# Two key tiles in each block of value matmuls, the router's product turned round, and a new table of places

### What does this kernel compute?

```python
x = x + attention(layernorm(x))            # x: (16, 512, 256) float32, 16 heads of 16, softmax over 512 keys
h = layernorm(x)
scores = (einsum("btd,ed->bte", h, router_w) + router_b) / temp   # 8 experts
gates  = sinkhorn(scores)                  # 3 rounds, per batch
topk_vals, topk_idx = top_k(gates, 2)
topk_gates = topk_vals / (sum(topk_vals) + 1e-8)
# each token goes to its two experts: (relu(h wg) * (h wp)) wo, 256 -> 512 -> 256
x = x + sum(gathered * topk_gates)
```

### Which lines change?

Values are weighed for two key tiles at once (units 2 and 10 of each sixteen, instead of 2, 6, 10 and 14); `prob` gets two more slots, which lie in the half of `wup` that is loaded only after the last value matmul. The router's product has the weights stationary, 8 of 32 columns filled, in four column strips, in the unit of such a block; VectorE transposes the result in blocks of 32 and scales it two units later. MISC, the places of layer norm, of the turns and of the early routing groups' steps are new.

```diff
@@ -29,23 +29,23 @@
 
 
 MISC = [
-    ("max_rows", 3, "act", "prev", (3,)),
+    ("max_rows", 3, "act", "prev", (5,)),
     ("q_proj", 1, "act", "cur", (0, 1, 3, 4)),
-    ("xn_cols", 0, "act", "routed", (6,)),
-    ("xn_cols", 1, "act", "routed", (7,)),
-    ("router", 0, "dve", "routed", (10, 11)),
-    ("k_proj", 1, "act", "cur", (12, 13, 15, 16)),
-    ("v_proj", 0, "dve", "cur", (22, 23, 24, 26)),
+    ("xn_cols", 0, "act", "routed", (7,)),
+    ("xn_cols", 1, "act", "routed", (8,)),
+    ("router", 0, "dve", "routed", (10,)),
+    ("k_proj", 1, "act", "cur", (13, 14, 15, 16)),
+    ("v_proj", 0, "dve", "cur", (21, 22, 23, 25)),
     ("max_rows", 0, "act", "cur", (25,)),
-    ("v_proj", 1, "dve", "cur", (30, 31, 32, 34)),
+    ("v_proj", 1, "dve", "cur", (29, 30, 31, 36)),
     ("x_cols", 0, "act", "next", (36,)),
-    ("x_cols", 1, "act", "next", (38,)),
-    ("max_rows", 1, "act", "cur", (39,)),
-    ("q_proj", 0, "act", "next", (40, 41, 42, 43)),
+    ("max_rows", 1, "act", "cur", (38,)),
+    ("x_cols", 1, "act", "next", (39,)),
+    ("q_proj", 0, "act", "next", (41, 43, 44, 45)),
     ("k_proj", 0, "act", "next", (46, 47, 48, 49)),
     ("max_rows", 2, "act", "cur", (53,)),
-    ("att_out", 0, "dve", "prev", (54, 55, 56, 57)),
-    ("att_out", 1, "dve", "prev", (58, 59, 60, 61)),
+    ("att_out", 0, "dve", "prev", (52, 53, 54, 55)),
+    ("att_out", 1, "dve", "prev", (56, 57, 60, 61)),
 ]
 
 
@@ -111,6 +111,7 @@
 
 
 DVE_UNIT, DVE_ROUTE, DVE_LATE = 1.11, 0.35, 0.75
+POOL_UNITS = (1, 4, 5, 6, 7, 8, 9, 18, 19, 20, 45, 46, 47, 51, 52, 53)
 
 
 def dve_work():
@@ -125,11 +126,11 @@
         if present(b, "cur"):
             for s in range(UNITS_A_BATCH):
                 work[at + s] += 0.62
-        for who, some in (("prev", (3, 6, 10, 19, 22, 36, 39, 43)), ("cur", (51, 54))):
+        for who, some in (("prev", (4, 11, 13, 20, 23, 37, 40, 44)), ("cur", (52, 56))):
             for s in some:
                 if present(b, who):
                     work[at + s] += 0.62
-        for who, some in (("next", {5: 0.7, 7: 0.7, 9: 0.4, 18: 0.7, 21: 0.7}), ("prev", {59: 0.7, 63: 0.7}),
+        for who, some in (("next", {5: 0.7, 7: 0.7, 9: 0.4, 24: 0.7, 28: 0.7}), ("prev", {59: 0.7, 63: 0.7}),
                           ("routed", {0: 0.4, 2: 1.6})):
             for s, us in some.items():
                 if present(b, who):
@@ -164,7 +165,8 @@
                 if ROUTE_EVACS[name] == "dve":
                     work[u + 1] += DVE_ROUTE
             if eng == "dve":
-                while late(u) + max(0.0, work[u] + DVE_ROUTE - DVE_UNIT) > DVE_LATE:
+                while (late(u) + max(0.0, work[u] + DVE_ROUTE - DVE_UNIT) > DVE_LATE
+                       or n < EARLY_GROUP and u % UNITS_A_BATCH in POOL_UNITS):
                     u += 1
                 work[u] += DVE_ROUTE
             at[eng].setdefault(u, []).append((n, name, it))
...
@@ -357,6 +360,7 @@
         zrow = sb("zrow", [P, E], F32)
 
         wup = sb("wup", [P, RING, 2, KT, FF], F32)
+        prob_odd = wup[:, RING // 2:, :, :, :].rearrange("p r a k n -> p r (a k n)").rearrange("p r (j n) -> p r j n", j=GH)
         wos = sb("wos", [P, NE * FT, E], F32)
 
         gs = xc
...
 
             return rounds * (METAS // RING) + r // RING
 
+        def prob_of(t):
+
+            return prob[:, t, :, :] if t < 2 else prob_odd[:, t - 2, :, :]
+
         def wait_job(eng, key):
             eng.wait_ge(job_full[bank_of(key)], filled(key))
 
@@ -553,13 +563,13 @@
                     for t in range(TT):
                         last = nc.tensor.transpose(o[:, t * P:(t + 1) * P], xn[:, t, arg * P:(arg + 1) * P], ident[:, :])
                 elif name == "router":
-                    if piece == 0:
-                        for k in range(KT):
-                            wait_emptied(pe, ("xn_cols", k, b))
-                    for t in range(2 * piece, 2 * piece + 2):
-                        for k in range(KT):
-                            last = mm(o[:, t * NE:(t + 1) * NE], xnc[:, k, t * P:(t + 1) * P], rwT[:, k, :],
-                                      k == 0, k == KT - 1)
+                    for k in range(KT):
+                        wait_emptied(pe, ("xn_cols", k, b))
+                    for k in range(KT):
+                        blocks = xnc[:, k, :].rearrange("p (t j r) -> p j t r", t=TT, j=4)
+                        for j in range(4):
+                            last = mm(o[32 * j:32 * j + 32, 0:P].rearrange("p (t r) -> p t r", t=TT), rwT[:, k, :],
+                                      blocks[:, j, :, :], k == 0, k == KT - 1)
                 if piece == pieces - 1:
                     last.then_inc(job_full[bank], 1)
 
@@ -619,16 +629,17 @@
                 wait(pe, exp_done, n - 1)
                 mm(s2[:, u % 2, :], kst[0:SROWS, h, t * P:(t + 1) * P], qst[0:SROWS, h, :]).then_inc(s2_full, 1)
 
-            def weigh_values(b, g, t):
-
-                pe.wait_ge(exp_done, b * UNITS + g * STEP + GH * (t + 1))
-                if t == 0:
+            def weigh_values(b, g, pair):
+
+                pe.wait_ge(exp_done, b * UNITS + g * STEP + 2 * GH * (pair + 1))
+                if pair == 0:
                     wait(pe, o_read, b * GROUPS + g)
-                if g == 0 and t % 2 == 0:
-                    wait_emptied(pe, ("v_proj", t // 2, b))
-                for j in range(GH):
-                    last = mm(pv[32 * j:32 * j + 32, :], vau[:, t, GH * g + j, :], prob[:, t % 2, j, :],
-                              t == 0, t == TT - 1)
+                if g == 0:
+                    wait_emptied(pe, ("v_proj", pair, b))
+                for t in (2 * pair, 2 * pair + 1):
+                    for j in range(GH):
+                        last = mm(pv[32 * j:32 * j + 32, :], vau[:, t, GH * g + j, :], prob_of(t)[:, j, :],
+                                  t == 0, t == TT - 1)
                 last.then_inc(pv_part, 1)
 
             psum_g, psum_p = (s1[:, 0, :], s1[:, 1, :]), (s2[:, 0, :], s2[:, 1, :])
@@ -718,9 +729,9 @@
                         if do2:
                             score_keys(b2, g2, s)
                         if s == 2 and do3:
-                            weigh_values(b3, g3, TT - 1)
-                        if s in (6, 10, 14) and do2:
-                            weigh_values(b2, g2, (s - 6) // 4)
+                            weigh_values(b3, g3, 1)
+                        if s == 10 and do2:
+                            weigh_values(b2, g2, 0)
                         for n, name, it in ROUTE_AT["pe"].get(UNITS * b + at, ()):
                             route(n, name, it)
                         for name, arg, _, who, places in MISC:
...
@@ -878,10 +890,10 @@
                 n = b * UNITS + g * STEP + u
                 t = u // GH
                 act.wait_ge(s2_full, n + 1)
-                if u % GH == 0:
-
-                    wait(act, pv_part, (b * GROUPS + g) * TT + t - 1)
-                nc.scalar.activation(prob[:, t % 2, u % GH, :], s2[:, u % 2, :], ACT.Exp).then_inc(exp_done, 1)
+                if u % (2 * GH) == 0:
+
+                    wait(act, pv_part, (b * GROUPS + g - 1) * 2 + t // 2 + 1)
+                nc.scalar.activation(prob_of(t)[:, u % GH, :], s2[:, u % 2, :], ACT.Exp).then_inc(exp_done, 1)
 
             def route(n, name, it):
                 _, count, nt, half = group_of(n)
@@ -1011,7 +1023,7 @@
                 wait_job(dve, key)
                 if name == "v_proj":
 
-                    wait(dve, pv_part, ((b - 1) * GROUPS + GROUPS - 1) * TT + 2 * arg + 2)
+                    wait(dve, pv_part, ((b - 1) * GROUPS + GROUPS - 1) * 2 + arg + 1)
                     last = nc.vector.tensor_tensor(
                         vau[:, 2 * arg:2 * arg + 2, :, 0:D],
                         src.rearrange("p (t h d) -> p t h d", t=2, h=H),
@@ -1023,13 +1035,18 @@
                                                    src.rearrange("p (t e) -> p t e", t=2),
                                                    xres[:, 2 * arg:2 * arg + 2, :], ALU.add)
                 elif name == "router":
-                    n = routed_in(b - 2)
-                    first, _, _, half = group_of(n)
-                    t0 = (b - 2 - first) * TT
-                    last = nc.vector.scalar_tensor_tensor(
-                        out=sc[:, half, t0:t0 + TT, :], in0=src[:, 0:TT * NE].rearrange("p (t n) -> p t n", t=TT),
-                        scalar=tinv[:, 0:1], in1=per_expert(rbt[:, :], TT), op0=ALU.mult, op1=ALU.add)
+                    wait(dve, logits_set, b - 2)
+                    last = nc.vector.transpose(logits[:, :, :].rearrange("p t n -> p (t n)"), src[:, 0:TT * 32])
                 last.then_inc(job_read[bank], 1)
+
+            def scale_logits(b):
+                n = routed_in(b - 2)
+                first, _, _, half = group_of(n)
+                t0 = (b - 2 - first) * TT
+                wait_emptied(dve, ("router", 0, b))
+                nc.vector.scalar_tensor_tensor(
```

(32 more changed lines are left out.)

### What does the profiler show before the change?

One profiled execution on the slowest core, in us unless ns is written; L12 is line 12 of the kernel. 1 busy time (PEld: TensorE's weight loads), 2 busy tenths in 40 slices (PEclk: granted clock), 3 DMA queues, 4 the chain that ended last, 5 costly groups with the idle time before them and its releaser, 6 DMA issues.

```text
span 1989.1 us, 29782 instructions
## 1 busy us (share of the span) xinstructions
PE 1893.1 (95%) x9758; PEld 1176.6 (59%) x9759; DVE 1114.4 (56%) x2216; ACT 853.7 (43%) x1576; POOL 816.2 (41%) x962
## 2 busy tenths in 40 slices
PE   4899999999999999999999989999999999999996
PEld 2334444444444444444444338888888888888885
DVE  4688878887787887887888932223111111111111
ACT  2566666666566666566666651111111111111110
POOL 2123322322235532244532553444676444454442
PEclk8999999999899999999999999999999999999998
DMA  3312222222222221222221226555786565555552
GB/s 87 79 52 93 81 68 94 80 76 77 75 76 77 89 83 60 86 80 66 91 78 60 84 63 199 149 131 151 133 156 140 151 154 131 156 137 148 157 134 27
DMA packets 197483, 204.26 MB, mean 103 GB/s; under 512 B 49961, under 2 KB 156449, under 8 KB 197345
## 3 DMA queue, kind: packets, MB, share of 16 engines
q1 hardware_dynamic: 165184, 164.74, 26.1%
q0 software_dynamic: 31360, 37.38, 12.0%
q10 hardware_dynamic: 800, 0.39, 0.1%
HBM read 115.37 MB, written 35.82 MB: 76 GB/s over the span
## 4 chain that ended last, share of the span: by engine, by line
PE 79%; DVE 8%; ACT 3%; issue 3%; DMA 2%; POOL 2%; SPq 1%; ACTq 0%; DVEq 0%; POOLq 0%
PE s L654 25%; PE s L494 17%; PE misc L494 13%; PE pv L667 12%; PE pv L494 9%; DVE mx L1270 4%; PE s L644 2%; ACT prob L884 1%; DVE stats L994 1%; ACT qk L817 1%; DVE xn L1004 1%; PE misc L544 1%; DVE att L1253 1%; POOL rstd L1432 1%; ACT parts L817 1%
## 5 line engine op out<-in xcount | busy, mean ns | idle before, releaser
L1270 DVE TENSOR_REDUCE mx<-s 128x1 f32<-128x512 f32 x1024 | 678.1, 682 | 192.2 <-PE s L494 185.4
L884 ACT ACTIVATE prob<-s 128x512 f32<-128x512 f32 x1024 | 594.9, 598 | 422.8 <-PE s L494 420.9
L494 PE MATMUL s<-stacks 101*128 101x512 bf16 (+1 forms) x2048 | 598.1, 385 | 51.0 <-DVE mx L1270 22.0
L654 PE MATMUL s<-xin,wup 128*128 128x256 f32 x2272 | 507.0, 380 | 2.7 <-DMA wup<-in_L_ffn_wp 2.7
L654 PEld LDWEIGHTS s<-xin,wup 128*128 128x128 f32 x2272 | 431.9, 191 | 62.8 <-issue 4.2
L494 PEld LDWEIGHTS s<-stacks 101*128 101x128 bf16 (+1 forms) x2048 | 184.5, 99 | 323.7 <-DVE mx L1270 110.1
L1518 POOL DMA_INDIRECT out<-prob,meta x142 | 225.9, 1591 | 344.6 <-DVE prob L1285 261.2
L916 ACT ACTIVATE xc<-s 128x512 f32<-128x512 f32 x142 | 84.8, 597 | 530.1 <-PE s L654 530.1
L1278 DVE TENSOR_TENSOR qk<-xc,s 128x512 f32<-128x512 f32 x142 | 97.7, 688 | 370.4 <-PE s L654 370.4
L494 PE MATMUL pv<-prob,vau 128*32 128x512 f32 x2048 | 274.4, 608 | 11.9 <-ACT prob L884 9.3
L667 PE MATMUL pv<-wos,qk 128*128 x1136 | 258.5, 380 | 0.9 <-DVE qk L1278 0.9
(11 more groups left out here) (174 smaller groups left out, 1363.4 us busy)
## 6 DMA issues: line engine op xcount, KB each, us to landing
stacks<-parts SPq DMA_DIRECT2D x762, 64.0 KB
wup<-in_L_ffn_wg SPq DMA_DIRECT2D x71, 512.0 KB, 4.6
wup<-in_L_ffn_wp SPq DMA_DIRECT2D x71, 512.0 KB, 5.6
xin<-in_L_attn_x SPq DMA_DIRECT2D x16, 512.0 KB, 4.0
xres<-in_L_attn_x SPq DMA_DIRECT2D x16, 512.0 KB, 3.9
xn_scratch<-xn SPq DMA_DIRECT2D x16, 512.0 KB, 3.1
out<-xres SPq DMA_DIRECT2D x16, 512.0 KB, 4.1
wos<-in_L_ffn_wo SPq DMA_DIRECT2D x16, 256.0 KB, 2.7
```

The source lines that it names most:

```text
L494: return nc.tensor.matmul(o, l, r, start=start, stop=stop)
L654: last = nc.tensor.matmul(o[half][:, part * TILE:(part + 1) * TILE], wup[:, r % RING, which, k, (2 * half + part) * P:(2 * half + part + 1 ...
L884: nc.scalar.activation(prob[:, t % 2, u % GH, :], s2[:, u % 2, :], ACT.Exp).then_inc(exp_done, 1)
L1270: nc.vector.tensor_reduce(mx[:, g % 2, s % TT, s // TT:s // TT + 1], s1[:, s1_bank(g * STEP + s), :], AX_X, ALU.max)\
```

### How fast was the old version?

| | us |
|---|---|
| median of three | 1990.51 |
| lowest, highest | 1988.39, 1994.77 |
| profiled execution | 1990.84 |
| its span in the profile | 1989.1 |
| TensorE busy in the span | 1893.1 (95%) |
| VectorE busy | 1114.4 (56%) |
| ScalarE busy | 853.7 (43%) |
| GpSimd busy | 816.2 (41%) |

### Faster or slower?

The edit saved 1.2% of the run time.

| | before | changed |
|---|---|---|
| median, us | 1992.64 (1988.39 to 1999.37, 4 runs) | 1968.72 (1965.07 to 1973.41, 4 runs) |
| ratio to before | | 0.9878, 95% interval 0.9842 to 0.9914 |
| profiled execution, its span, us | 1990.84, 1989.1 | 1968.44, 1966.7 |

What follows compares the result with a forecast made beforehand. The prediction took TensorE to set the time in attention: 1990.5 us less 48 saved (32 pairs, 16 router) plus 19 given back makes 1961.5, forecast as 1962 us, range 1943 to 1985.

Steps and rivals of the forecast that it cites:

- TensorE sets the time in attention: In attention TensorE is busy 432.27 of 447 us, so work taken off it comes off the end, as far as VectorE keeps up.
- 86% busy: VectorE in attention, already 82% busy, would be 86% busy, while it empties its three banks and idles behind pairs.
- The router, forecast 16 us: Router's piece, 0.81 us twice a batch, turned round beside a pair needs about 0.6 us in all: 1.0 us saved sixteen times.
- The pairs, forecast 32 us: Value matmuls: a second tile in the same block saves one narrow-wide change, 0.25 us for each of 128 pairs.
- What is given back, forecast 19 us: New waits, one more VectorE transpose a batch, less some slow two-input steps beside GpSimd: 1.2 us a batch.
- the scores behind each pair: TensorE issues no scores for about 2 us; rival: it then waits 0.5 us after every pair, 64 us, about 2006 us.
- wait in unit 26: Evacuation of the first value projection waits for a whole pair issued in that unit, about 1 us longer than a single block.

### Why the prediction came out in its range, and which of its terms did not

The forecast was 1962 us (1943 to 1985): 48 us saved on TensorE, 19 us given back. The kernel took 1968.7 us beside 1992.6, a gain of about 24 us. The main cause is the turned router product: put alone into the kernel before, it made it 21.5 us faster (1968.9 beside 1991.0 us, ratio 0.9892, interval 0.9874 to 0.991). Taken alone out of the changed kernel, it cost 18 us. The pairs and the new table and places, together, add little beyond it. For the twelve batches of attention from 200 to 1060 us the traces split the gain step by step (work is TensorE's time from start to start, less its waits):

| step, us over twelve batches | work | waits | together |
|---|---|---|---|
| the router turned round | -21.3 | -1.1 | -22.4 |
| then the pairs, beside the old table | -17.9 | +13.7 | -4.2 |
| then the new table and places | -8.2 | +7.8 | -0.4 |

The split depends on the order of the steps; each is one execution.

**TensorE sets the time in attention, so work taken off it comes off the end.** This held for the router and hardly for the rest. Where only the router's work fell by 1.17 us a batch and the waits stayed at 1.31 us, the batch fell by 1.27 us. Most of the work that the pairs and the table saved came back as waits. VectorE's throughput was not the limit: it was forecast to be 86% busy and was 82% (368.6 of 447 us).

**The router, forecast 16 us.** Right in kind and a little small: 1.72 us a batch became 0.55, and the time fell by 21.5 us. Over twelve batches the product itself took 15.9 us less (23.0 to 7.1) and the work around it 5.4 us less. The old form loaded eight times a 128 by 128 block of activations (two records each) to stream 8 columns past it, and each record took about 0.11 us. Columns do not explain that: a projection streams 256 of them in about 0.22 us a record. Nor does a fixed cost of a record, as the turned form has 16 records too. Whether the narrower weight loads or the four strips side by side save more was not tried. The Trainium skill, in "TensorEngine Tiling (Array Packing)", "When to Use Tiling", names this swap for a narrow moving side, with four column tiles where that side is 32 wide. The traces agree, with 1.72 us before and 0.55 us after.

**The pairs, forecast 32 us, 0.25 us for each of 128.** This term failed. The prediction took the filling and draining at a change between narrow and wide matmuls, and the stretch of the neighbours, for time that a pair saves in full. A pair starts 1.86 us before the next work where two single blocks take 2.00 us. With the neighbours the pairs saved 1.46 us of TensorE's work in a batch without routing steps, 0.18 us each. Over twelve batches they saved 13.1 us beside the new table and 17.9 us beside the old one, 0.14 to 0.19 us each. Little of that reached the end: with the blocks single again the changed kernel took 1966.1 us, ratio 0.9879, as with pairs. Beside the old table and places the pairs brought the ratio from 0.9892 to 0.9869, about 5 us, beside the table with one piece moved from 0.9811 to 0.979, about 4 us. None of these steps is clear of its interval. The same page of the Trainium skill says under "Key Properties" that changing the tiling mode drains TensorE. The trace agrees in direction: a second block in the same mode is 0.14 us cheaper than the first.

**What is given back, forecast 19 us.** Too small, and looked for in the wrong place. Waits rose by 1.89 us in a batch without routing steps, and by 20.4 us over twelve batches, 1.70 us each, where 1.2 was forecast. The prediction expected TensorE to wait for VectorE at the scores behind each pair and VectorE to wait in unit 26. From 205 to 1080 us TensorE's waits for VectorE before score matmuls fell, from 13.6 to 6.8 us. From 205 to 1101 us VectorE waited 6.0 us in all for value blocks before emptying value projections. The largest of the new waits was for a bank and came from the table: the last piece of the second value projection had gone to unit 36, its bank was emptied in unit 37 behind a turn of 0.70 us, and the row maxima of unit 38 needed that bank. TensorE stood 1.32 us there in most batches. With this one piece in unit 35 the changed kernel took 1946.5 us, 17.5 us less (ratio 0.979, interval 0.9759 to 0.9822). The order of VectorE's two steps also explains most of why pairs were worth nothing beside the table as it is: with single blocks TensorE reached the same bank about a block later, and waited 0.80 us in front of the block instead, for the turn itself. With the piece in unit 35, and for single blocks the turn in unit 36, the pairs were worth their 4 us.

**The table and the places.** The prediction gave them no term of their own. In a batch with single blocks they took 0.95 us off the other work (49.61 to 48.66) and added 1.03 us of waits (1.31 to 2.34), so little was left. With the old ones put back, pairs and turned router kept, the kernel took 1963.2 us (ratio 0.9869), no slower than the changed one. VectorE's shorter steps did not count: it was busy 1114.3 us with the router's change alone and 1091.7 us in the changed kernel, at equal times.

**Sum.** Up to the fifteenth batch's opening job, near 1060 us, TensorE's work fell by 51 us (998.5 to 947.8), where 48 were forecast for all of attention, and its waits rose by 27 us (56.6 to 83.9), where 19 were. The total of the work came out by luck: the pairs saved less than their 32 us, and the router's surroundings and the new table, which had no term, filled the gap. So the time lay in the range, 7 us above the forecast, although two of the three terms did not hold.

Of the 27 us of waits 6.9 lie in the start, before the third batch's opening job (29.0 to 35.9 us), and that job came 3.6 us later (199.7 to 203.3). The forecast had no term for it. In the first batch TensorE idled 11.3 us instead of 6.8, 8.2 of it (5.4 before) for the key and query stacks from memory, and the granted clock of the first 70 us was 0.83 instead of 0.90. Neither the table nor the pairs alone account for this: with the old table and places put back, that job came at 204.3 us, with single blocks at 203.9, both at a clock of 0.83; with the router alone changed it came at 197.9, at 0.90, and with the one piece moved to unit 35 at 200.7, at 0.83. The cause stays open.

### What carries over to other kernels?

Price a small product by its weight loads and not by its columns: where the moving side is 8 columns wide, put the narrow operand into the array and stream the wide one, in column strips side by side. Here that took the product from 1.72 to 0.55 us.

Work taken off the bottleneck engine can be lost again at the next bank that another engine empties. So after such a change look for the one wait that recurs at the same place of every batch, and see what stands ahead of the emptying in the other engine's order: here one number in a table was worth 17.5 us, against some 5 us or less for the pairing of the blocks.

### What did the runs show of the hardware that was not expected?

A row that shows no idle time can still hide a loss. With single blocks and the turned router, TensorE's work outside value blocks and router differed by 0.95 us a batch between the old table (49.61) and the new one (48.66), with the same matmuls in both. A part of it is where small jobs stand: a projection of 256 columns right behind a value block starts its follower 0.54 us later, one elsewhere 0.44 us. Ten such jobs, two of them transposes at half that loss, stood behind blocks in a batch of the old table, and five in one of the new, which makes about 0.4 us by estimate. The rest is not explained.

VectorE's steps on the same shapes took different times. In the kernel before, 24 of the 58 normalising products (`att<-o_turned,rden`, two inputs) overlapped a step of GpSimd with two inputs of 128x512, and took 754 ns on the mean; the other 34 took 426 ns. In the changed kernel none of 58 overlapped such a step, and the mean was 425 ns. Two layer norm steps took 1.22 us while such a step of GpSimd ran beside them, and 0.73 us where none did (kernel before, start and duration first):

```profile
679.42 0.73 DVE L1004 TENSOR_SCALAR xin<-xin,mv,rstd 128x256 f32<-128x256 f32 x2
...
680.28 1.15 POOL L1437 TENSOR_TENSOR rest<-qk,parts 128x512 f32<-128x512 f32 x1 [5.00 <-ACT parts L817]
...
682.19 1.16 POOL L1441 TENSOR_TENSOR parts<-rest,parts 128x512 bf16<-128x512 f32 x1
...
682.61 1.22 DVE L1004 TENSOR_SCALAR xin<-xin,mv,rstd 128x256 f32<-128x256 f32 x2
```
